# Float16 transposes issued row by row, the exponential in halves, and the products two steps later, in a masked attention kernel

## The edit

The lag of the TensorE transposes, with the stages tied to it, goes from 22 to 24 steps and that of the float16 products from 26 to 28; the scaling of the output comes one step nearer to them. The exponential of the float16 half is taken in two pieces of 1024, each followed by its cast. On SyncE's queue the four transposes of a row stand together, and the adjacency loads are placed behind or between rows. A few steps of the normalisation in the last rounds are moved later.

```diff
-    TURN_LAG = 22
+    TURN_LAG = 24
     HIGH_LAG = TURN_LAG + 1
     LOW_LAG = TURN_LAG + 2
     PV_LAG = TURN_LAG + 5
-    F_LAG = 26
+    F_LAG = 28
     OUT_LAG = F_LAG + F_BLOCKS
...
-            def turn_firsts(r, u):
-                for k in range(2):
-                    turn_part(r, u, 0, k)
+            def turn_row(r, u, then=None):
+                for n, (s, k) in enumerate(((0, 0), (0, 1), (1, 0), (1, 1))):
+                    turn_part(r, u, s, k)
+                    if then is not None:
+                        then(n)
...
+                def next_adj(b, k):
+                    if nxt is not None:
+                        load_adj(sp, sh, adj_rows, i + 1, nxt[1], b, k)
+                def last_loads(n):
+                    if n > 0:
+                        next_adj(1, n)
+                    if new_k:
+                        load_k(i, nxt[0], (2 * n, 2 * n + 1))
...
-                    turn_firsts(i - 1, 3)
-                    turn_part(i - 1, 3, 1, 0)
-                if nxt is not None:
-                    for k in range(PARTS):
-                        load_adj(sp, sh, adj_rows, i + 1, nxt[1], 0, k)
-                if not first:
-                    turn_part(i - 1, 3, 1, 1)
+                    turn_row(i - 1, 3)
+                next_adj(0, 0)
+                next_adj(0, 1)
+                turn_row(i, 0)
+                next_adj(0, 2)
+                next_adj(0, 3)
                 if new_v:
                     reload_v(i, p, 0)
-                turn_firsts(i, 0)
-                for k in range(2):
-                    turn_part(i, 0, 1, k)
...
-                turn_firsts(i, 1)
-                if nxt is not None:
-                    load_adj(sp, sh, adj_rows, i + 1, nxt[1], 1, 0)
-                turn_part(i, 1, 1, 0)
-                if nxt is not None:
-                    for k in (1, 2):
-                        load_adj(sp, sh, adj_rows, i + 1, nxt[1], 1, k)
-                turn_part(i, 1, 1, 1)
+                turn_row(i, 1)
+                next_adj(1, 0)
+                turn_row(i, 2, last_loads)
...
-            def exp_f(r, u):
-                act.wait_ge(nmax_ready, ROWS * r + (u + 1))
-                if due(r):
-                    act.wait_ge(sum_done, 2 * (r - 1) + (u // QB + 1))
-                nc.scalar.activation(row_f[u % 2][:], row_f[u % 2][:], ACT.Exp, bias=nmax[:, u:u + 1], scale=-1.0,
-                                     accum_out=sums[:, u, 0:1]).then_inc(f_done, 1)
+            def exp_f(r, u, k):
+                if k == 0:
+                    act.wait_ge(nmax_ready, ROWS * r + (u + 1))
+                    if due(r):
+                        act.wait_ge(sum_done, 2 * (r - 1) + (u // QB + 1))
+                tile = row_f[u % 2][:, k * PIECE:(k + 1) * PIECE]
+                nc.scalar.activation(tile, tile, ACT.Exp, bias=nmax[:, u:u + 1], scale=-1.0,
+                                     accum_out=sums[:, u, k:k + 1]).then_inc(f_done, 1)
...
-                        if at == 0:
-                            exp_f(r, u)
-                        if at == 2:
-                            first_part(r, u, 0)
-                        if at == 3:
-                            first_part(r, u, 1)
+                        if at in (0, 2):
+                            exp_f(r, u, at // 2)
+                        if at in (1, 3):
+                            first_part(r, u, at // 2)
...
-                    r, t = behind(i, s, OUT_LAG + 4)
+                    r, t = behind(i, s, OUT_LAG + 3)
```

More of the change, by code:

```diff
@@ L538, in attention @@
         nmax = sb("nmax", [P, ROWS])
-        sums = sb("sums", [P, ROWS, 3])
+        sums = sb("sums", [P, ROWS, 4])
         rsum = sb("rsum", [P, ROWS])
@@ L696, in round_ @@
                     load_wo(p)
-                if new_k:
-                    load_k(i, nxt[0], (6, 7))
-                turn_part(i, 2, 1, 1)
             load_wo(0)
@@ L718, in _ @@
             round_(ROUNDS - 1, p, GROUPS - 1)
-            turn_firsts(ROUNDS - 1, 3)
-            for k in range(2):
-                turn_part(ROUNDS - 1, 3, 1, k)
+            turn_row(ROUNDS - 1, 3)
         @block.gpsimd
@@ L774, in round_ @@
                     second_parts(i - 1, 3)
-                    if norming:
-                        normalise(i - 2, g - 1)
-                    load_total(i - 1, g, before)
+                    if not norming:
+                        load_total(i - 1, g, before)
                 if scoring:
                     second_parts(i, 0)
+                if norming:
+                    normalise(i - 2, g - 1)
+                    load_total(i - 1, g, before)
                 if not first:
@@ L932, in exp_t @@
                 nc.scalar.activation(tile, tile, ACT.Exp, bias=nmax[:, u:u + 1], scale=-1.0,
-                                     accum_out=sums[:, u, k + 1:k + 2]).then_inc(t_done, 1)
+                                     accum_out=sums[:, u, k + 2:k + 3]).then_inc(t_done, 1)
             def first_part(r, u, k):
-                act.wait_ge(f_done, ROWS * r + (u + 1))
+                act.wait_ge(f_done, 2 * (ROWS * r) + (2 * u + k + 1))
                 h, b = u // QB, u % QB
@@ L995, in steps @@
                         copy_o(r, t // HEAD)
-                    r, t = behind(i, s, OUT_LAG + 4)
+                    r, t = behind(i, s, OUT_LAG + 3)
                     if r is not None and t % HEAD == 0:
                         scale_y(r, t // HEAD)
-                    if s == 4 and norming:
+                    if s == 8 and norming:
                         deviation(i - 2)
@@ L1100, in steps @@
                         invert(r, t // HEAD)
-                    for at, work in ((2, row_stats), (3, moments), (5, inverse_std)):
+                    for at, work in ((6, row_stats), (7, moments), (9, inverse_std)):
                         if s == at and norming:
```

## What the kernel has to compute

```python
adj = jnp.maximum(adjacency_matrix, jnp.eye(n))
keys = jnp.einsum('nj,hjk->hnk', node_matrix, Wks)      # x is 4096 x 256
queries = jnp.einsum('nj,hjk->hnk', node_matrix, Wqs)   # 8 heads, key_dim 64
values = jnp.einsum('nj,hjk->hnk', node_matrix, Wvs)
atts = jnp.einsum('hqk,hmk->hqm', queries, keys) / key_dim ** 0.5
atts = atts - 1e+16 * (1.0 - adj)[None, :, :]
atts = jax.nn.softmax(atts, axis=-1)
y = jnp.einsum('hqm,hmk,hko->qo', atts, values, Wo)
x = _layernorm(x + y, axis=-1)
```

## Baseline

| what | value |
|---|---|
| median of three runs | 3179.51 us |
| the profiled execution's own time | 3174.27 us |
| span of its profile | 3172.7 us |
| TensorE matmul busy | 2796.7 us, 88% |
| VectorE, ScalarE, GpSimd busy | 69%, 76%, 66% |
| SyncE's DMA queue, time of its packets | 84.8% of 16 engines |
| mean granted TensorE clock | 0.947 of full speed |
| waits of SyncE's queue for ScalarE and for GpSimd, 400 to 2800 us | 74.6 us and 60.3 us |

### Profiler output for the unedited kernel

The page is one execution under the profiler, slowest core; times in us unless marked ns, Lnnn a source line. Parts: engine busy times, 40 slices in busy tenths (PEclk is TensorE's granted clock), DMA queues, the critical chain, the costliest instruction groups (busy, mean ns, idle before and its releaser), DMA issues.

```text
span 3172.7 us, 78164 instructions
## 1 busy us (share of the span) xinstructions
PE 2796.7 (88%) x19430; PEld 2146.0 (68%) x19430; DVE 2192.0 (69%) x6108; ACT 2398.8 (76%) x3688; POOL 2082.8 (66%) x1714
## 2 busy tenths in 40 slices
PE   7968999889987998899987989899897889988888
PEld 4425777777766777777765777777775667666666
DVE  4437777777776777777765777777775777677775
ACT  2547777788776877787776788778785788788887
POOL 0016777677775777777765677677775777776875
PEclk8989999999998999999998999999998999999999
DMA  4899998989999988989899898989999888889885
GB/s 154 286 325 246 202 213 197 216 201 211 216 232 244 219 207 203 217 201 214 199 221 242 203 217 196 215 201 214 215 203 265 206 202 201 201 186 208 189 204 107
DMA packets 1265355, 674.37 MB, mean 213 GB/s; under 512 B 1108896, under 2 KB 1175456, under 8 KB 1263520
## 3 DMA queue, kind: packets, MB, share of 16 engines
q1 hardware_dynamic: 1253920, 636.17, 84.8%
q0 software_dynamic: 11392, 37.76, 4.0%
HBM read 338.17 MB, written 62.91 MB: 126 GB/s over the span
## 4 chain that ended last, share of the span: by engine, by line
SPq 28%; PE 26%; DMA 13%; POOL 11%; issue 10%; DVE 2%; ACT 1%; POOLq 1%; DVEq 0%; ACTq 0%
SPq L642 21%; DMA turned<-part 9%; POOL part L733 5%; PE ps_oy L884 5%; PE ps_s L830 5%; PE ps_s L835 5%; PE ps_t L851 4%; DMA out_dram<-total 3%; SPq L85 3%; PE ps_oy L869 2%; PE ps_oy L860 2%; PE ps_oy L893 2%; SPq L75 2%; POOL mask L97 2%; POOL total L749 2%
## 5 line engine op out<-in xcount | busy, mean ns | idle before, releaser
L733 POOL TENSOR_TENSOR part<-row_f,part 128x1024 f16<-128x1024 f32 x512 | 1084.2, 2139 | 151.5 <-ACT part L942 149.8
L830 PE MATMUL ps_s<-k_sb,q_sb 128*128 128x512 f32 x2048 | 1026.6, 501 | 62.3 <-DVE ext L1031 35.6
L884 PE MATMUL ps_oy<-turned,vf_sb 128*128 128x256 f16 x4096 | 806.2, 280 | 280.9 <-DMA turned<-part 280.7
L1031 DVE CUSTOM_DVE_ANT_0 row_f<-ps_s,mask 128x512 f32<-128x512 f32 x1024 | 697.5, 686 | 433.9 <-PE ps_s L835 329.6
L1031 DVE CUSTOM_DVE_ANT_0 row_t<-ps_s,mask 128x512 f32<-128x512 f32 x1024 | 703.1, 687 | 326.3 <-PE ps_s L835 319.3
L97 POOL TENSOR_SCALAR mask<-stage 128x1024 bf16<-128x1024 f32 x512 | 528.3, 1043 | 567.4 <-DVE ext L1031 322.4
L950 ACT CAST high_w<-ps_t 128x512 fp32r<-128x512 f32 x1024 | 593.5, 580 | 348.1 <-PE ps_t L851 347.1
L835 PE MATMUL ps_s<-kx_sb,qx_sb 128*128 128x256 bf16 x4096 | 829.1, 285 | 0.0
L927 ACT ACTIVATE row_f<-row_f,nmax 128x2048 f32<-128x2048 f32 x256 | 513.5, 2006 | 296.1 <-DVE nmax L1043 295.6
L1051 DVE TENSOR_TENSOR low_w<-ps_t,high_w 128x512 bf16<-128x512 f32 x1024 | 703.4, 687 | 36.3 <-ACT high_w L950 26.9
L851 PE MATMUL ps_t<-ident,row_t 128*128 128x128 f32 x4096 | 633.6, 279 | 2.9 <-ACT row_t L932 2.9
(11 more groups left out here) (77 smaller groups left out, 1692.1 us busy)
## 6 DMA issues: line engine op xcount, KB each, us to landing
stage<-in_adj_dram SPq DMA_DIRECT2D x512, 512.0 KB, 6.4
turned<-part SPq DMA_TRANSPOSE x1024, 3.3
y_scr<-total POOLq DMA_DIRECT2D x48, 256.0 KB, 4.1
total<-y_scr POOLq DMA_DIRECT2D x48, 256.0 KB, 6.0
q_scr<-high SPq DMA_DIRECT2D x32, 256.0 KB, 2.3
q_sb<-q_scr SPq DMA_DIRECT2D x128, 64.0 KB, 2.3
qx_sb<-qx_scr SPq DMA_DIRECT2D x256, 32.0 KB, 2.1
v_scr<-v_hl SPq DMA_DIRECT2D x16, 512.0 KB, 3.6
```

The source lines that it names most:

```text
L733: nc.gpsimd.tensor_tensor(part[1][u % 2][:, cols], row_f[u % 2][:, cols], part[0][u % 2][:, cols], ALU.subtract).then_inc(second_done, 1)
L830: nc.tensor.matmul(ps_s[s % S_RING][:], q_sb[h][:, b * P:(b + 1) * P], k_sb[:, c * S_W:(c + 1) * S_W], start=True, stop=False)
L884: last = nc.tensor.matmul(ps_oy[h][:, 0, :], vf_sb[h][:, n, :], turned[s][h][:, n, :], start=(n == 0 and s == 0), stop=False)
L1031: nc.vector.tensor_tensor_reduce(row[:, at * S_W:(at + 1) * S_W], ps_s[m % S_RING][:], mask[b][:, c * S_W:(c + 1) * S_W], 1.0, 3e38, ALU.a ...
```

## Measured

The edit cost 6.9% of the run time.

The changed kernel takes 3399.37 us (3395.22 to 3408.01, four runs) against 3179.79 us before. The ratio is 1.0695, with a 95% interval of 1.0666 to 1.0724. It is slower by 220 us, where 128 us less was forecast, with a range of 2960 to 3185 us.

The account below looks back on a forecast made before the run. TensorE sets the pace, waiting about 4.6 us a round for DMA transposes; shifts of 4.3 us were cut to a likely 2.0 us a round, 128 us in 64 rounds: 3180 - 128 = 3052 us, range 2960 to 3185 us.

Parts of the forecast that it names:

- TensorE's wait for the transposes would mostly go: TensorE's wait for DMA transposes, about 4.6 us a round; the change was to remove 4.3 us, almost all of it.
- the shifts that were added up: Transpose wait: products 2.8 us later, first cast 1.0 us sooner, adjacency issue out of the way 0.5 us; together 4.3 us.
- shifts priced at 3.8 us: Transpose wait: two steps of lag, 2.8 us, and the first cast sooner by the split exponential, 1.0 us.
- The next limit would be SyncE's queue, at 42.5 us a round: SyncE's queue, next after TensorE's wait: without shorter issues a round can't fall much below 42.5 us.
- The sum went from 4.3 us down to 2.0 us a round: Whole round: not all of the 4.3 us turns into time; 2.0 us a round is the likely gain, 128 us in 64 rounds.
- The adjacency issue no longer stands between the transposes: about 0.5 us: SyncE's queue: the third transpose of row 1 no longer stands behind an adjacency load, about 0.5 us gained.
- The way to the other side: DMA throughput holds transposes; four back to back end later, 0.5 us more a round, 3212 us; chance of slower 0.16.
- The split exponential: ScalarE: four more activations, 0.31 us a row, 1.2 us a round, off the path; first cast about 1.0 us sooner.

## Review

### Why the prediction was wrong

**The main cause.** The change puts three of the four adjacency loads of the second query block among and behind the third row's transposes on SyncE's queue. GpSimd needs these loads for its next masks, and in the round that was read it idled 7.4 us before the three masks. It makes the fourth row's parts after the masks. SyncE's queue waits for these parts (398.0 us for GpSimd between 400 and 2800 us, 60.3 us before) and so is late with the next round's loads; VectorE waits for them too, to get the row's buffer back (316.6 us against 19.4 us), and TensorE stops for 5.4 us a round. With those three loads alone moved ahead of the third row's transposes, the changed kernel took 3085.99 us instead of 3399.37 us; with the new order alone, the old kernel took 3347.37 us instead of about 3176 us.

**The second cause.** In the last 16 rounds the normalisation and the reload of the running total were moved behind the parts of the first row on GpSimd. The load no longer flies under those parts, and the wait for the store no longer covers the wait for the casts. Putting them back alone gave 3335.1 us, 64 us less; putting them back with the three loads right gave 2998.99 us, 87 us less than without. The prediction didn't mention this part of the diff at all, and by the count of score matmuls it made about 56 of the 108 us that the last 16 rounds lost.

**TensorE's wait for the transposes would mostly go: right as a number, but not shown to come from the shifts that were added up.** It was put at 4.6 us a round, of which 4.3 us were to go. In the changed kernel it fell from 245.1 to 20.5 us between 400 and 2800 us. But with the new queue order alone, without a single one of the shifts, it fell to 47.2 us too, in a kernel of 3347.37 us. With the lags alone, priced at 2.8 us a round, the wait was still 180.1 us and the time 3086.79 us; with everything but the queue order, so with shifts priced at 3.8 us, it was 161.0 us, 1.6 us a round less than before. With the order changed as well, but the three loads ahead of the third row's transposes, it was 58.1 us: the order, priced at 0.5 us, took away some 103 us between 400 and 2800 us, 1.9 us a round, more than all the other shifts. A wait that is measured in one kernel isn't taken away by adding up shifts of schedule: when the round gets shorter, the same queue has less time for its 16 transposes.

**The next limit would be SyncE's queue, at 42.5 us a round: near the mark, but not for this kernel.** With both faults mended a round takes 42.1 us, SyncE's queue waits for data 80.5 us between 400 and 2800 us and the DMA engines are 98% busy. Whether the queue or the engines set that pace isn't shown. That kernel, at 2998.99 us, lies inside the forecast range. Here another limit came first. The sum went from 4.3 us down to 2.0 us a round to allow for a next limit, but only TensorE's and SyncE's waits had been read for it. GpSimd's waits entered no term, although it, too, takes its data from that queue and gives VectorE its buffers.

**The step that failed** is the one that counted the new order only as "The adjacency issue no longer stands between the transposes: about 0.5 us". It counted what the moved loads no longer delay, and not what now delays them. SyncE runs one program in order, with waits in it; a load whose own condition is met still stands behind every wait and every issue ahead of it. The moved loads stand behind the third row's transposes and feed GpSimd; GpSimd's parts of the fourth row, made after the masks, hold the same queue for 8.0 us in the round that was read, before it comes to the next round's loads. In place of a gain of 0.5 us a round, the new order alone cost the old kernel 171 us, 2.7 us a round. What the term did count was there, and larger: with everything else as changed, the new order with those three loads ahead of the third row's transposes ran the middle at 42.1 us a round and the old order at 43.9 us (3085.99 against 3126.97 us). The Trainium skill says in "DMA: Bandwidth & Descriptors", section "Anatomy of one DMA", that the DMA engines don't wait on semaphores and that such a wait happens on the issuing sequencer before dispatch. The trace agrees: the 398.0 us are waits of SyncE's sequencer, and in one round the last load left at 1553.35 us, after the last transpose of the third row at 1551.42 us.

**The way to the other side: the right place, the wrong mechanism and size.** It had four transposes back to back end later than before, with 0.5 us a round more and 3212 us. The transposes weren't late for TensorE, and grouping them costs nothing visible: with those three loads moved ahead they still stand four together, and the kernel beats the old one by 2.7%. It was the adjacency loads that came late, and between 1400 and 2200 us they took a round from 45.3 us (800 x 32 / 565 score matmuls) to 47.9 us (800 x 32 / 534), where the lags alone would have brought it to 44.0 us (582).

**The split exponential: about as cheap as thought, off the path.** One piece takes 1151 ns against 2006 ns for the whole, 0.3 us a row as forecast; with the reads of the accumulator ScalarE was busy 2542.3 us in place of 2398.8 us, 2.2 us a round instead of 1.2. It wasn't tried alone. In the middle of the run, though, the kernel with the longer lags alone and the one with everything but the queue order, which has the two pieces besides, make 582 and 583 score matmuls from 1400 to 2200 us: no gain shows.

### What to carry to other kernels

When a transfer is moved in a queue that is issued in order, write down two lists: what it no longer delays, and every wait that now stands ahead of it. Then ask who consumes the transfer; if the consumer is also the engine that a wait in the queue is for, even one for another row and a round earlier, the move can close a ring, in which each is late because the other is. Such a delay comes out in a buffer's wait (here VectorE's, for a row that GpSimd still reads), two engines away from the line that was changed. And read each hunk of a diff at the stage where it runs: the last 16 of 64 rounds held half of this loss, and half of that half came from a hunk that the forecast didn't name.

### What the runs showed of the hardware that wasn't expected

TensorE ran at the lower of its two clock levels behind the long waits that were looked at, so such a wait costs more than its length. The changed kernel before and after a wait of 6.19 us that ended at 1521.65 us, and behind the one that ended at 1568.57 us (stretch, its us, busy time of the engines, granted clock, DMA share, GB/s):

```profile
1510.00:1514.90 4.90, 4.82 (x38) 3.70 (x37) 3.43 (x10) 4.47 (x8) 2.81 (x4) 1.00 0.99 250
...
1521.60:1526.00 4.40, 4.35 (x19) 3.27 (x19) 3.35 (x10) 1.72 (x3) 4.38 (x4) 0.52 0.77 157
1526.00:1532.00 6.00, 6.00 (x46) 4.80 (x45) 4.07 (x11) 3.63 (x7) 2.16 (x2) 1.00 1.08 249
```

```profile
1568.50:1573.00 4.50, 4.43 (x19) 3.29 (x19) 3.37 (x12) 1.72 (x3) 4.48 (x4) 0.50 0.78 159
```

The granted clock is 1.00 ahead of the wait, 0.52 for some 4 us behind it and 1.00 again: 2.4 GHz, then 1.2, then 2.4. Over the whole run the same 19430 matmuls kept TensorE busy 2796.7 us before, 2871.9 us in the changed kernel at a mean granted clock of 0.922, and 2744.4 us at 0.974 with both faults mended: 128 us of busy time between the last two, for the same work.

A busy share of the DMA engines near 90% wasn't the end, and it doesn't tell what they move: from 1400 to 2200 us it was 91% in the kernel before at 213 GB/s, 90% in the changed kernel at 202 GB/s, and 98% at 229 GB/s with both faults mended. So 91% left room for 7.5% more traffic, and about the same share went with 5% less.
